# A graph network on one core: the list of first destinations is loaded in another order of dimensions and at another place in the load queue

### Which function is being tuned?

```python
h = relu(layernorm(x))
h1 = relu(h @ pre_w1 + pre_b1) @ pre_w2 + pre_b2
msg = relu(h1[src] @ conv_w + conv_b)
agg = segment_sum(msg, dst)
x = x + tanh(relu(concat(h1, agg) @ post_w1 + post_b1) @ post_w2 + post_b2)
h = relu(layernorm(x))
x = x + segment_sum(h[dst][dst], src)      # second layer
```

### Which lines change?

The two loads that put the first destinations together are issued after the loads of conv_w, post_w1, pre_b2 and conv_b instead of before them (behind all five loads that `fuse_loaded` counts), and each is described to the DMA with the 32 positions of a unit as the outer dimension and the units as the inner one. The words moved, and where they go, are the same.

```diff
             load_x(0)
             load_square(w2, pre_w2, fuse_loaded)
             load_x(1)
-            edge_firsts = dst_flat[DENSE_FROM * 16 * SUPER:UNITS * 16 * SUPER]\
-                .rearrange("(b n e) -> b n e", n=16 * TILES, e=P)[:, 0:DENSE * TILES, 0]
-            listed = first_list.rearrange("(b n) -> b n", n=DENSE * TILES)
-            sp.dma_start(listed[0:DENSE_UNITS, :], edge_firsts).then_inc(firsts_listed, 16)
-            sp.dma_start(listed[DENSE_BLOCKS - 1:, :], edge_firsts[DENSE_UNITS - 1:, :]).then_inc(firsts_listed, 16)
             load_square(conv, conv_w, fuse_loaded)
             load_square(post_h, post_w1[0:HID, :], fuse_loaded)
             sp.dma_start(b2[:, :], pre_b2.rearrange("(k p) -> p k", p=P)).then_inc(fuse_loaded, 16)
             sp.dma_start(conv_b_wide[:, :], conv_b.partition_broadcast(P)).then_inc(fuse_loaded, 16)
+            edge_firsts = dst_flat[DENSE_FROM * 16 * SUPER:UNITS * 16 * SUPER]\
+                .rearrange("(b n e) -> b n e", n=16 * TILES, e=P)[:, 0:DENSE * TILES, 0]
+            listed = first_list.rearrange("(b n) -> b n", n=DENSE * TILES)
+            for here, there in ((listed[0:DENSE_UNITS, :], edge_firsts), (listed[DENSE_BLOCKS - 1:, :], edge_firsts[DENSE_UNITS - 1:, :])):
+                sp.dma_start(here.rearrange("b n -> n b"), there.rearrange("b n -> n b")).then_inc(firsts_listed, 16)
             sp.wait_ge(pool_step, 1)
```

### What did one profiled run look like?

The page is one execution under the profiler, slowest core; times in us unless marked ns, Lnnn a source line. Parts: engine busy times, 40 slices in busy tenths (PEclk is TensorE's granted clock), DMA queues, the critical chain, the costliest instruction groups (busy, mean ns, idle before and its releaser), DMA issues.

```text
span 3393.9 us, 81985 instructions
## 1 busy us (share of the span) xinstructions
PE 2841.8 (84%) x29569; PEld 2189.2 (65%) x29582; DVE 2058.4 (61%) x3384; ACT 1623.5 (48%) x2588; POOL 2412.4 (71%) x2536
## 2 busy tenths in 40 slices
PE   4976768889888889889888898898997988997886
PEld 3754455667666676667667676676775766775664
DVE  4975544656656666656666666566666666665443
ACT  2443344455455455455455454554554554554431
POOL 2327777777777777777777777777777777777773
PEclk9986788999999999999999999999999999999996
DMA  5536677888888898889888888888888888888885
GB/s 125 173 138 166 198 234 233 246 256 269 250 264 265 237 274 271 247 263 282 235 269 272 246 270 259 253 269 246 273 269 241 272 271 241 269 275 232 278 256 142
DMA packets 437379, 825.72 MB, mean 243 GB/s; under 512 B 258515, under 2 KB 261395, under 8 KB 436321
## 3 DMA queue, kind: packets, MB, share of 16 engines
q0 software_dynamic: 160448, 491.29, 48.5%
q1 hardware_dynamic: 260613, 326.59, 31.8%
q10 hardware_dynamic: 15920, 2.48, 0.4%
HBM read 766.09 MB, written 56.77 MB: 242 GB/s over the span
## 4 chain that ended last, share of the span: by engine, by line
PE 36%; POOL 24%; DMA 19%; issue 12%; DVE 4%; ACT 3%; SPq 1%; DVEq 1%; ACTq 0%; POOLq 0%
POOL gat_f L880 17%; PE ps L1876 14%; DMA over<-msg_table 13%; PE ps L1850 5%; PE ps L1826 5%; DMA gat_f<-msg_table,idx 4%; POOL x_sb L880 4%; POOL hT L880 3%; PE ps L2005 2%; PE ps L1861 2%; PE ps L1838 2%; ACT over L1004 2%; PE ps L1942 2%; PE ps L1952 1%; PE ps L1933 1%
## 5 line engine op out<-in xcount | busy, mean ns | idle before, releaser
L880 POOL DMA_INDIRECT gat_f<-msg_table,idx x1664 | 1575.0, 947 | 593.1 <-issue 493.0
L1876 PE MATMUL ps<-over 128*128 128x272 bf16 x7056 | 927.8, 290 | 146.0 <-DMA over<-msg_table 108.6
L1876 PEld LDWEIGHTS ps<-over 128*128 128x128 bf16 x7056 | 702.9, 102 | 344.1 <-issue 119.3
L994 ACT ACTIVATE over<-ps 128x392 uint8<-128x392 f32 x816 | 404.3, 496 | 788.1 <-PE ps L1861 785.3
L1004 ACT ACTIVATE over<-over 128x1088 bf16<-128x1088 uint8 x336 | 761.2, 2265 | 16.0 <-issue 14.5
L1457 DVE TENSOR_TENSOR over<-ps,over 128x128 f32 x311 | 90.7, 292 | 1109.5 <-PE ps L1838 921.8
L1850 PE MATMUL ps<-onehots 128*128 128x294 bf16 x3224 | 533.6, 311 | 36.2 <-DVE over L1457 29.2
L1445 DVE TENSOR_TENSOR onehots<-ps,key 128x2352 bf16<-128x2352 int16 x403 | 553.1, 1372 | 0.0
L1443 DVE TENSOR_TENSOR onehots<-ps,slo 128x1024 bf16<-128x1024 f32 x403 | 489.9, 1216 | 5.5 <-DVE over L1489 4.1
L880 POOL DMA_INDIRECT hT<-msg_table,idx x412 | 393.0, 954 | 125.5 <-issue 122.8
L880 POOL DMA_INDIRECT x_sb<-msg_table,idx x412 | 392.1, 952 | 125.5 <-issue 119.7
(11 more groups left out here) (234 smaller groups left out, 2449.1 us busy)
## 6 DMA issues: line engine op xcount, KB each, us to landing
over<-msg_table SPq DMA_DIRECT2D x168, 768.0 KB
over<-msg_table SPq DMA_DIRECT2D x168, 576.0 KB
count_table<-cnt SPq DMA_DIRECT2D x403, 73.5 KB
c_batch<-count_table SPq DMA_DIRECT2D x154, 178.5 KB
gat_f<-msg_table,idx POOLq DMA_INDIRECT x1664
msg_table<-onehots SPq DMA_DIRECT2D x24, 768.0 KB, 3.2
hT<-msg_table,idx POOLq DMA_INDIRECT x412
x_sb<-msg_table,idx POOLq DMA_INDIRECT x412
```

What stands on the lines that cost most here:

```text
L880: pool.indirect_dma_start(rows_of(i % SLOT, k), None, msg_table, bass.IndirectOffsetOnAxis(ap=idx[:, i, k:k + 1], axis=0))\
L994: act.activation(dense[side][:, slot:slot + GROUP, :].rearrange("p s h -> p (s h)"), ps[:, 5, 0:2 * HILO], ACT.Copy).then_inc(win_kept, 1)
L1876: last = pe.matmul(ps[:, 1 + half, 0:2 * SLOTS], rows_in[:, q % 2, j, at:at + P], staged[:, q % 2, j, :], start=(q == 0 and j == 0 and par ...
```

### How long did it take before?

| | us |
|---|---|
| median of 3 runs | 3402.82 |
| lowest, highest | 3401.47, 3408.31 |
| the profiled execution's own time | 3395.71 |
| span in its profile | 3393.9 |

### What did the forecast say?

The prediction took one DMA issue in the preamble as the limit, not arithmetic or bandwidth: conv_b 25 us earlier, 1 us given back to small loads, so 3402.8 - 24 = 3379 us, range 3372 to 3390.

### Did it help?

Change in run time: -0.74%.

The changed kernel took 3374.54 us (median of 4 runs, 3369.76 to 3380.90) against 3402.69 us before: a ratio of 0.9926, 95% interval 0.9912 to 0.9940, so faster by 20 to 30 us.

The account below looks back on a forecast made before the run.

Parts of the forecast that it names:

- The hold, read from the row of DMA busy tenths: Preamble: SyncE held 26.56 us with engines about one tenth busy, read as one of sixteen DMA engines working through 736 four-byte elements.
- 36 ns for each word: Destination load in the preamble: 26.56 us / 736 four-byte elements taken as 36 ns each, an estimate.
- Some 2 us: Destination load with the 32 positions outside: each engine would have about 46 elements, taking some 2 us.
- conv_b at 18 us: Preamble: conv_b issued at about 4 us, landing at 15.4 us after 11.41 us, taken as 18 us for shared engines.
- The whole chain moves by 25 us: From GpSimd's wait for conv_b onward: everything moves earlier by 42.9 - 18 = 25 us.
- given back 1 us to the remaining small loads: Preamble: one microsecond of the gain goes back to the remaining small loads, which now crowd together.
- The main loop starts earlier by the same amount: Behind the preamble: messages, gathers and main loop have no slack to give and start earlier by the same amount.
- The rival: Preamble: positions-outside load not spread, holds SyncE 26.56 us before remaining weights and edges; about 3401 us; within 0.2% given 0.05.

### Why was the prediction right, and where its steps were off?

The forecast was 3379 us (3372 to 3390), faster with a chance of 0.93; measured were 3374.54 us, a gain of 28 us where 24 had been forecast.

**The main cause.** The load that puts the 736 first destinations together had 23 blocks as its outer dimension. All its words then went through one of sixteen DMA engines, and SyncE, which issues every load of the preamble in order, was held at the next issue for 26.56 us. The bias conv_b, and with it the normalized x, the message products and twelve gathers of GpSimd, waited for that. With 32 positions outside the load is spread, and the pair is issued in 1.39 us. The order of the dimensions alone, at the old place, gave the whole gain (3370.72 us, ratio 0.9921, interval 0.9904 to 0.9937); the new place alone gave nothing (ratio 0.9996, 0.9983 to 1.0009). The one engine is read from counts of packets: copies of these words by themselves with 17, 23 and 31 outer entries show one packet more than they have words, those of 16 and 32 show 16 more, and the very pair of the kernel before shows 1 + 16 more. And loading the 23 blocks as 16 and 7, in the old order of words, also removes the hold (3371.98 us in one run).

**The hold, read from the row of DMA busy tenths: right.** I took "one tenth busy, nothing moved, one issue of 26.56 us" as one engine working through four-byte words. The reading held, though the tenths alone could not tell one engine from two: the share of the sixteen engines' time was 12.2% in the hold (8 to 28 us), and 6.2 to 8.4% in copies of 23 x 23 words by themselves. The 23 blocks as the reason held too. The Trainium skill's page "DMA: Bandwidth & Descriptors" (section "Why a DMA increments its semaphore by 16 and not by 1") has it as a rule: the largest number of engines, at most 16, that divides the slowest dimension; 23 is prime. Copies of seven different outer counts agree.

**36 ns for each word: right as an order of size, but taken for a constant, which it is not.** With list words side by side one engine took 29 ns a word on an idle core; with list words 128 bytes apart, as the changed order writes them, 14 ns. So the change makes the words cheaper besides spreading them. Nor is the hold the time of all the words, as dividing 26.56 us by 736 assumed: on an idle core the same pair holds SyncE for 22.57 us and has landed after 31.38 us, some 40 ns a word. The hold was 26.56 us in the kernel before and 37.19 us when the pair is issued behind the weights. That the other traffic lengthens it is my reading of these three; I did not vary the traffic by itself.

**"Some 2 us" for the spread load: the words took less, the load took longer.** On an idle core all 752 packets of 32 x 23 words in the new order lie within 0.9 us, but the copy landed 7.14 us after its issue; in the changed kernel the pair landed 7.0 and 9.5 us after its issues. SyncE did wait for that: it issued the next load at 15.10 us, 2.5 us after the one before had been issued, just as the second of the pair landed. It cost the path nothing, as VectorE was released by the last of the twelve gathers, whose chain starts at conv_b.

**conv_b at 18 us: too late by 6 us.** The prediction took the 11.41 us from issue to landing of the kernel before and added 2.6 us because the x and base loads now share the engines. Measured were 7.79 us, from 4.09 us, and GpSimd was released at 11.95 us. Sharing was not what counted: the packets of SyncE's queue took 55% of the sixteen engines' time while conv_b was under way before, and 76% after. What goes with the shorter landing is that the words are no longer ahead of conv_b in the queue. With the words ahead of it conv_b took 11.41 us, 9.59 us (new order alone) and 10.88 us (16 and 7 blocks); with the words behind it 7.79 us, 6.1 us (new place alone) and 6.1 us (31 positions and one). That the words ahead of it cause the difference is my reading of these six kernels.

**"The whole chain moves by 25 us": right in size, by two errors that cancel.** conv_b came 42.86 - 11.95 = 30.9 us earlier, but VectorE only 26.95 us. From GpSimd's release to VectorE's took 61.65 - 42.86 = 18.8 us before and 34.70 - 11.95 = 22.75 us after: the bias sum (L827) took 1.53 us instead of 0.61, the issue of a single gather up to 1.93 us against 1.38 us before, and the last one needed 4.77 us to land instead of 3.48. The prediction had given back 1 us to the remaining small loads; it was 4 us. Why is not shown: the DMA engines were not busier in this stretch (73% of their time from 12 to 34.6 us, against 79% from 43 to 61.6 us before).

**"The main loop starts earlier by the same amount": right.** The first gather of the loop moved from 227.16 to 200.62 us, 26.54 us, and the loop behind it kept its length.

**The rival (the words are held just as long, now in front of the remaining weights, time about 3401 us): its mechanism is real.** It is what happens with the new place and the old order: the hold grew to 37.19 us, the last weights landed at 55.9 us, the message products started at 55.95 us against 55.06 us before, the first 32 of them took 6.51 us instead of 3.47 us at half the granted clock, after 33.30 us without work for TensorE, and the time stayed at 0.9996 of before. It did not come about because the new order spreads the words.

### What carries over to other kernels?

Where a profile shows one DMA issue of many microseconds and next to no DMA traffic beside it, look at the outer dimension of the transfer issued just before. A prime count above 16 of small pieces (17, 23, 31 here) went through one engine, and with over 700 words the queue behind it stood. Turning the pattern so that a multiple of 16 is outside, or cutting 23 into 16 and 7, cured it. Moving such a load behind the urgent ones did not: it held up the next thing that somebody waits for. And when many loads are pulled forward together, count on part of the gain going back (4 of 31 us here, in the bias sum and the gathers).

### What did the runs show of the hardware that I had not expected?

- Four-byte words written side by side in DRAM cost about twice as much on one DMA engine as words written 128 bytes apart (29 against 14 ns a word from issue to landing less 1.79 us, 22 to 25 against 12 ns from the first packet to the last, both measured twice), whether the source words were 512 bytes or 64 KB apart. The copies do not show why.
- 23 x 32 words on one engine hold SyncE's next issue for 22.57 us even on an idle core, and 713 words in the new order held it for 9.8 us in the kernel with 31 positions and one. With the same 736 words loaded as 16 x 32 and 7 x 32 no issue took more than 0.91 us. How large a backlog on one engine it takes is not shown, as none between was run inside a pair.
- Spreading such words shortens the words, but not what follows them: the packets of 16 x 23 words lie within 0.9 us, where those of 17 x 23 words on one engine take 9.7 us, yet from one copy to the next it was 5.59 us against 13.10 us. After the last packet of a spread copy 3.4 us (16 x 23) and 5.0 us (32 x 23) passed before the next copy started. The copies do not show what fills them.
- In the kernel with the new place alone, TensorE was without work for 33.30 us, its granted clock read 0.50 in the next 6 us, and the same 32 products took 6.51 us instead of 3.47 us. A late load cost there twice, by the wait and by the clock after it.
